# Context values in seven pieces over seven PSUM banks, and one part buffer for each of the eight query units

## The chip, the cores and the metric

The kernel runs on one core of a Trainium2 chip. The core has five engines with instruction queues of their own: TensorE (PE; its weight loads are listed apart as PEld), VectorE (DVE), ScalarE (ACT), GpSimd (POOL) and SyncE (SP), which here only issues DMAs. Engines wait for each other through semaphores. TensorE writes to PSUM, which has eight banks of 512 fp32 values in each of 128 partitions. The metric is the device time of one execution in microseconds (us), less being better.

## What is computed

Two decoder layers over 2048 tokens of width 256, each with self-attention (a state space in the first layer), attention to a context of 1601 rows, and experts; a layer norm follows each. The change touches two places. The first layer's attention to the context takes the tokens themselves as queries and the context as keys and values, with one head:

```
def _L0_xattn_ref(q, k, v, W_out):
    scale = 1.0 / jnp.sqrt(jnp.float32(HEAD_DIM))
    scores = jnp.einsum('bqd,bkd->bqk', q, k) * scale
    attn = jax.nn.softmax(scores, axis=-1)
    out = jnp.einsum('bqk,bkd->bqd', attn, v)
    return jnp.einsum('bsd,ed->bse', out, W_out)
```

The second layer's has sixteen heads of width 16, a causal mask and projections of its own:

```
qh = jnp.einsum('btd,ed->bte', q, w_q).reshape(B, T, N_HEADS, D_HEAD).transpose(0, 2, 1, 3)
...
scores = jnp.einsum('bhqd,bhkd->bhqk', qh, kh) / np.sqrt(D_HEAD).astype(jnp.float32)
if CAUSAL:
    mask = jnp.triu(jnp.ones((T, Tk), dtype=bool), k=1)
    scores = jnp.where(mask[None, None], -jnp.inf, scores)
attn = jax.nn.softmax(scores, axis=-1)
out = jnp.einsum('bhqk,bhkd->bhqd', attn, vh)
```

## The kernel before

The program runs its stages one after the other; the engines meet at the end of each block, and a block ends when the last engine has come to its end. The queues are written out by hand: each engine does its instructions in the order of the code.

**The context stage** (`attend_context`, tiles named `ctx_...`). The output projection is put into the values first: `values` = context x `W_out`, made from the transposed context `keysT` in 13 tiles of 128 context rows (`KT`, the last has 65), D = 256 columns each, in two halves of the contraction (`DB`). Every operand of the attention is kept as a high part and a low part (the difference), so that three products of the faster format stand for one. TensorE's part begins at L770: it waits for the weights, makes the values of eight tiles (`VT`) into the four banks of `scores`, waits for `values_kept`, makes the other five into the same banks, waits until all three pieces are kept, and begins with the scores of the first query tile (`score`, L725). ScalarE copies the keys (L832), then the values (L835, `values_high`) in three pieces, which are eight tiles, four tiles and the last; VectorE forms the low part of the keys (L819) and of the values (L822, `values_low`, its count is `values_kept`). Then sixteen query tiles go by: scores into four banks (`scores`), maximum (L791), softmax (L840), turning through two banks (`turned`, L742, copied at L848 and L801), mixing through two more banks (`mixed`, L749). While one tile is mixed the next one's scores are made. SP loads weights for the next stage meanwhile.

**The heads stage** (`attend_heads`, tiles `heads_...`). In its first block TensorE makes the queries in eight units (two halves of 128 columns, by four groups of 512 tokens) through four PSUM banks, `product` (L1839). Each is cut into three bf16 parts: ScalarE copies the first part (L1850), VectorE forms the rest (L1860), ScalarE copies the second part (L1853), VectorE forms the third (L1863). The parts go to four buffers, `parts`, used twice; SP stores them to DRAM (`store_queries`, L1758), the first four units in this block, and loads the columns of the first four heads back from there (`load_columns`, L1768), four DMAs after unit 1 and eight after unit 3, having waited for the stores (L1808). The stores of units 4 to 7 are issued in the second block (L1973), between loads of the values and of `w_o`. Before ScalarE writes a part buffer for the second time, it waits for the store of the buffer's first content:

```
if n >= B:
    act.wait_ge(parts_stored[n % B], n // B * (len(QUERY_RUNS) * 16))
nc.scalar.activation(parts[n % B][:, 0, :], product[n % B][:], ACT.Identity).then_inc(part1, 1)
```

## Time and profile before

| | us |
|---|---|
| median of three runs | 1939.41 |
| the three runs | 1933.07, 1939.41, 1939.7 |
| the profiled execution | 1930.69 |
| its span, first to last instruction | 1929.0 |

Over the span TensorE is busy for 86%, VectorE for 59%, ScalarE for 46% and GpSimd for 31%; the mean granted clock of TensorE is 0.931. In the views PEclk is that clock as a share of full speed: 1.00 is 2.4 GHz, 0.50 is 1.2 GHz, and a value between is a mean over a stretch in which it changed. A matmul's end is modelled, and matmuls overlap, so the time from one start to the next is what a matmul costs in a row of them. The context stage lies between about 589 and 795 us of the span, the first block of the heads stage between 1197 and 1221.

### The profile page before, as it was taken

How to read it: one execution, taken by the hardware profiler on the slowest of the kernel's cores; microseconds unless marked ns; L12 is line 12 of the kernel's file. 1: busy time of each engine (PE TensorE's matmuls, PEld its weight loads, DVE VectorE, ACT ScalarE, POOL GpSimd, SP SyncE). 2: the span in 40 equal slices, each digit the busy share in tenths (PEclk: the TensorE clock that was granted, in tenths of full speed). 3: DMA queues.
4: the chain of work that ended last, by engine and by line, in shares of the span. 5: the costliest groups of instructions: out<-in, count | busy, mean ns of one | idle time of the engine just before them, and what ended most of it. 6: DMA issues, size and time to landing. Idle time of an engine off the chain costs nothing. (4 is left out here: it accounts for less than half of the span.)

```text
span 1929.0 us, 30462 instructions
## 1 busy us (share of the span) xinstructions
PE 1666.2 (86%) x9899; PEld 1145.8 (59%) x9900; DVE 1131.6 (59%) x2039; ACT 894.0 (46%) x1672; POOL 597.9 (31%) x451
## 2 busy tenths in 40 slices
PE   6989998989876999779999977799998999983693
PEld 3347777777655999659999975233332333352573
DVE  6457687878743444541111116898886888877213
ACT  3477777777503333354344333146564565641111
POOL 0009999999910111013333321110100001000241
PEclk9789999999988999989999997689998999996797
DMA  2005556565606000156777751620202002004264
GB/s 80 3 11 116 121 112 128 108 126 107 125 11 244 0 0 0 40 196 195 231 222 209 225 151 33 205 58 3 60 2 61 2 3 60 2 2 153 73 180 120
DMA packets 93827, 182.25 MB, mean 94 GB/s; under 512 B 14771, under 2 KB 54925, under 8 KB 88189
## 3 DMA queue, kind: packets, MB, share of 16 engines
q1 hardware_dynamic: 67916, 136.89, 22.1%
q0 software_dynamic: 25792, 43.85, 13.0%
q8 instruction: 65, 1.06, 0.2%
q14 instruction: 54, 0.43, 0.1%
HBM read 120.26 MB, written 31.09 MB: 78 GB/s over the span
## 5 line engine op out<-in xcount | busy, mean ns | idle before, releaser
L2136 DVE TENSOR_REDUCE heads_partial<-heads_round 128x1 f32<-128x401 f32 (+11 forms) x715 | 368.6, 576 | 73.3 <-PE heads_round L2038 44.9
L597 POOL TENSOR_TENSOR mamba_read<-mamba_state,mamba_c_all 128x1024 f32<-128x1024 f32 x128 | 323.8, 2736 | 149.0 <-DVE mamba_state L577 147.0
L2120 ACT ACTIVATE heads_probs<-heads_scores 128x1024 f32<-128x1024 f32 (+4 forms) x296 | 259.6, 918 | 209.0 <-PE heads_scores L2068 208.8
L577 DVE TENSOR_TENSOR_SCAN mamba_state<-mamba_decay,mamba_a_log,mamba_ring 128x512 f32<-128x512 f32 x192 | 230.8, 1262 | 58.3 <-ACT mamba_decay L540 33.9
L2038 PE MATMUL heads_round<-heads_k,heads_q 96*128 96x401 bf16 (+11 forms) x715 | 229.9, 363 | 19.3 <-DVEq L2151 9.0
L540 ACT ACTIVATE mamba_decay<-mamba_dt,mamba_rate 128x512 f32<-128x512 f32 x256 | 184.4, 720 | 104.9 <-DVE mamba_state L577 100.5
L484 PEld LDWEIGHTS mamba_ring<-mamba_diag_b,mamba_x 128*128 128x128 f32 x1536 | 180.0, 192 | 26.3 <-issue 22.2
L2038 PEld LDWEIGHTS heads_round<-heads_k,heads_q 96*128 96x128 bf16 x715 | 63.6, 98 | 214.1 <-DVE heads_partial L2136 149.0
L484 PE MATMUL mamba_ring<-mamba_diag_b,mamba_x 128*128 128x128 f32 x1536 | 181.2, 275 | 2.2 <-issue 2.2
L2068 PE MATMUL heads_scores<-heads_q,heads_k 99*128 99x512 bf16 (+4 forms) x592 | 164.4, 360 | 4.8 <-issue 4.8
L496 PE MATMUL mamba_y_ps<-mamba_read,ident 128*128 128x512 f32 x288 | 139.4, 608 | 32.0 <-POOL mamba_read L597 32.0
L2018 POOL TENSOR_SCALAR_AFFINE_SELECT heads_probs<-heads_probs 128x512 f32<-128x512 f32 (+1 forms) x52 | 33.0, 635 | 428.8 <-ACT heads_probs L2120 428.8
L1491 DVE TENSOR_TENSOR route_plain<-route_answer_ps,route_b 128x256 f32<-128x256 f32 x39 | 16.6, 425 | 236.1 <-PE route_answer_ps L1392 236.1
L1381 PEld LDWEIGHTS route_hiddenT_ps<-route_rowsT,route_W 128*128 128x128 f32 x1248 | 147.7, 195 | 3.8 <-issue 1.5
L1381 PE MATMUL route_hiddenT_ps<-route_rowsT,route_W 128*128 128x128 f32 x1248 | 148.3, 278 | 1.3 <-ACT route_rowsT L1432 1.2
L2085 PE MATMUL heads_mixed_ps<-heads_probs,heads_quad_values 128*32 128x512 f32 (+4 forms) x1184 | 144.4, 560 | 1.2 <-POOL heads_probs L2018 1.2
L1392 PE MATMUL route_answer_ps<-route_W,route_hiddenT 128*128 x624 | 141.2, 379 | 1.0 <-DVE route_answer L1495 1.0
L1392 PEld LDWEIGHTS route_answer_ps<-route_W,route_hiddenT 128*128 128x128 f32 x624 | 115.5, 190 | 15.5 <-issue 1.4
L1332 POOL DMA_INDIRECT route_rows_out<-route_answer,route_give x39 | 63.7, 1635 | 139.4 <-DVE route_answer L1495 115.4
L1432 ACT ACTIVATE route_rowsT<-route_turned_ps,route_ln_b,route_ln_g 128x128 f32<-128x128 f32 x78 | 31.5, 454 | 159.4 <-PE route_turned_ps L1373 159.4
L516 ACT ACTIVATE mamba_diag_b<-ident,mamba_b_col 128x128 f32<-128x128 f32 x256 | 98.4, 387 | 1.1 <-PEq L41 1.1
L496 PEld LDWEIGHTS mamba_y_ps<-mamba_read,ident 128*128 128x128 f32 x288 | 49.6, 192 | 73.1 <-POOL mamba_read L597 38.0
(449 smaller groups left out, 2668.1 us busy)
## 6 DMA issues: line engine op xcount, KB each, us to landing
route_W<-in_L_ffn_W_dram SPq DMA_DIRECT2D x39, 1024.0 KB, 5.2
mamba_inner<-mamba_read POOLq DMA_DIRECT2D x56, 512.0 KB, 5.5
mamba_c_all<-mamba_spread SPq DMA_DIRECT2D x64, 256.0 KB, 3.3
heads_q<-heads_q SPq DMA_DIRECT2D x16, 384.0 KB, 5.5
heads_k<-heads_k SPq DMA_DIRECT2D x20, 300.2 KB, 8.5
route_b<-in_L_ffn_b_dram SPq DMA_DIRECT2D x39, 128.0 KB, 3.2
choice_W<-in_L_ffn_W1T_dram SPq DMA_DIRECT2D x8, 512.0 KB, 3.7
choice_W<-in_L_ffn_W3T_dram SPq DMA_DIRECT2D x8, 512.0 KB, 4.5
```

The lines of the kernel that those rows point to most:

```text
L484: last = nc.tensor.matmul(to[:, tb * P:(tb + 1) * P], dtxT(c, tb)[:, m * P:(m + 1) * P], diag_b[k % DIAGS][:, tb, :], start=True, stop=True)
L496: last = nc.tensor.matmul(y_ps[:, m0 + e, :], ident[:], read[p % READS][:, e, :], start=(n == 0), stop=(n == NS - 1), skip_group_check=True)
L540: nc.scalar.activation(decay[u % DECAYS][:], dt[:, m, c * C:(c + 1) * C], ACT.Exp, scale=rate[:, m, n:n + 1]).then_inc(decay_ready, 1)
L577: nc.vector.tensor_tensor_scan(state[p % STATES][:, u % PAIR, :], decay[u % DECAYS][:], ring[:, slot_of_unit[u] % RING, :], carry[:, n, m: ...
L597: nc.gpsimd.tensor_tensor(read[p % READS][:], state[p % STATES][:], c_all[k % 2][:].unsqueeze(1).broadcast_to([P, PAIR, C]), ALU.mult).the ...
L1381: last = nc.tensor.matmul(hiddenT_ps[h][:, f, :], W1[h][:, b, f * P:(f + 1) * P], rowsT[h][:, b, :], start=(b == 0), stop=(b == DB - 1))
L1392: last = nc.tensor.matmul(answer_ps[:, 0:D], hiddenT[h][:, f, :], W2[:, bass.ds(e * FB + f, 1), :].rearrange("p a b -> p (a b)"), start=(f ...
L2038: last = nc.tensor.matmul(to[:, 0:size], queries[h][j][0:ROWS, t * P:(t + 1) * P], keys[h][j][0:ROWS, c0:c0 + size], start=True, stop=not ...
L2068: last = nc.tensor.matmul(scores[p][0:m, e, c:512], keys[h][j][:, k * P:k * P + m], queries[h][j][:, g * GS + c:(g + 1) * GS], start=True, ...
L2085: last = nc.tensor.matmul(mixed_ps[j * VW:(j + 1) * VW, c:512], quad_values[h][0:m, k, j, :], probs[u % 2][0:m, j, c:512], start=(k == 0), ...
L2120: nc.scalar.activation(probs[u % 2][0:m, 2 * p:2 * p + 2, c:512], scores[p][0:m, :, c:512], ACT.Exp, scale=SCALE).then_inc(probs_ready, 1)
L2136: V.reduce_max(partial[:, j * GT + t, c:c + 1], source[:, 0:size], AX_X).then_inc(piece_done, 1)
```

## The change

Values: `VT` becomes 2, and there are seven pieces of two tiles (the last of one), each with a PSUM bank of its own: the four of `scores`, the two of `turned` and the first of `mixed`. TensorE makes all seven without a wait between them. ScalarE copies each piece when it is made, VectorE forms its low part. TensorE waits for four pieces (those in the banks of `scores`) before the first scores, and for all seven before the steps.

Queries: eight buffers `parts` instead of four, each with its own semaphore, so ScalarE doesn't wait for stores. VectorE, which relied on that wait, now waits for the second and third part of unit n - 4 before it writes the rest buffer again. In the second block the wait for all stores is on eight semaphores instead of four. SP's order of stores and loads is the same.

```diff
@@ -660,7 +660,6 @@
     CT = 4
     chunks = [range(c, min(c + CT, KT)) for c in range(0, KT, CT)]
     PRODUCTS = [(0, 0), (0, 1), (1, 0)]
-    VT = 8
     with ExitStack() as ctx:
         def sb(n, shape, dt=F32):
             return ctx.enter_context(nc.sbuf_tensor(f"ctx_{n}", shape, dt))
@@ -687,7 +686,15 @@
         keys_high, keys_low, values_high, query_high = sem("keys_high"), sem("keys_low"), sem("values_high"), sem("query_high")
         mixed_ready, share_ready, added, stats_left = sem("mixed_ready"), sem("share_ready"), sem("added"), sem("stats_left")
         NC = len(chunks)
-        value_pieces = [(0, VT, P), (VT, KT - 1, P), (KT - 1, KT, sizes[-1])]
+        VT = 2
+        places = [scores[:, c:c + 512] for c in range(0, 4 * 512, 512)] + [t[:].rearrange("p a b -> p (a b)") for t in turned] + [mixed[0][:]]
+        pieces = [(v, min(v + VT, KT)) for v in range(0, KT, VT)]
+        assert len(pieces) <= len(places) and (KT - 1) % VT == 0
+
+        def value_piece(n):
+            t0, t1 = pieces[n]
+            r = sizes[t1 - 1]
+            return t0, t1, r, places[n][0:r, 0:(t1 - t0) * D]
 
         def steps(eng, step):
 
@@ -768,19 +775,18 @@
                         mix(k, h, c)
 
                 pe.wait_ge(*w_arrived)
-                for v in range(0, KT, VT):
-                    if v:
-                        pe.wait_ge(values_kept, 1)
-                    for kt in range(v, min(v + VT, KT)):
+                for n, (t0, t1) in enumerate(pieces):
+                    for kt in range(t0, t1):
                         for b in range(DB):
-                            last = nc.tensor.matmul(scores[0:sizes[kt], (kt - v) * D:(kt - v + 1) * D],
+                            last = nc.tensor.matmul(places[n][0:sizes[kt], (kt - t0) * D:(kt - t0 + 1) * D],
                                                     keysT[:, b, kt * P:kt * P + sizes[kt]], wo[:, b, :],
                                                     start=(b == 0), stop=(b == DB - 1))
                     last.then_inc(values_ready, 1)
-                pe.wait_ge(values_kept, 3)
+                pe.wait_ge(values_kept, 4)
                 pe.wait_ge(keys_low, 1 + 2 * (KE - K))
                 score(0, 0, 0)
                 score(0, 0, 1)
+                pe.wait_ge(values_kept, len(pieces))
                 steps(pe, step)
 
             @block.vector
@@ -817,10 +823,10 @@
                         nc.vector.memset(part[:, :, K:KE].bitcast(F32), 0.0).then_inc(keys_low, 1)
                 dve.wait_ge(keys_high, 1)
                 nc.vector.tensor_tensor(keys[1][:, :, 0:K], keysT[:], keys[0][:, :, 0:K], ALU.subtract).then_inc(keys_low, 1)
-                for n, (t0, t1, r) in enumerate(value_pieces):
+                for n in range(len(pieces)):
+                    t0, t1, r, place = value_piece(n)
                     dve.wait_ge(values_high, n + 1)
-                    nc.vector.tensor_tensor(values[1][0:r, t0:t1, :].rearrange("p a b -> p (a b)"),
-                                            scores[0:r, t0 % VT * D:(t0 % VT + t1 - t0) * D],
+                    nc.vector.tensor_tensor(values[1][0:r, t0:t1, :].rearrange("p a b -> p (a b)"), place,
                                             values[0][0:r, t0:t1, :].rearrange("p a b -> p (a b)"), ALU.subtract).then_inc(values_kept, 1)
                 maximum(0, 0)
                 steps(dve, step)
@@ -830,10 +836,10 @@
             def _(act):
                 act.wait_ge(*w_arrived)
                 nc.scalar.activation(keys[0][:, :, 0:K], keysT[:], ACT.Identity).then_inc(keys_high, 1)
-                for n, (t0, t1, r) in enumerate(value_pieces):
-                    act.wait_ge(values_ready, min(n, 1) + 1)
-                    nc.scalar.activation(values[0][0:r, t0:t1, :].rearrange("p a b -> p (a b)"),
-                                         scores[0:r, t0 % VT * D:(t0 % VT + t1 - t0) * D], ACT.Identity).then_inc(values_high, 1)
+                for n in range(len(pieces)):
+                    t0, t1, r, place = value_piece(n)
+                    act.wait_ge(values_ready, n + 1)
+                    nc.scalar.activation(values[0][0:r, t0:t1, :].rearrange("p a b -> p (a b)"), place, ACT.Identity).then_inc(values_high, 1)
 
                 def softmax(k, h):
                     act.wait_ge(negtop_ready, k + 1)
@@ -1749,14 +1755,14 @@
         ones_made = outer.enter_context(nc.semaphore("heads_ones_made"))
         first_loaded = outer.enter_context(nc.semaphore("heads_first_loaded"))
 
-        parts = [keep(f"parts{h}", [P, PARTS, 512], BF16) for h in range(4)]
-        parts_stored = [outer.enter_context(nc.semaphore(f"heads_parts_stored{h}")) for h in range(4)]
+        UNITS_Q = DB * S // 512
+        parts = [keep(f"parts{n}", [P, PARTS, 512], BF16) for n in range(UNITS_Q)]
+        parts_stored = [outer.enter_context(nc.semaphore(f"heads_parts_stored{n}")) for n in range(UNITS_Q)]
 
         def store_queries(sp, n):
-            o, c = n // len(parts) * P, n % len(parts) * 512
+            o, c = n // (S // 512) * P, n % (S // 512) * 512
             for at, part, many in QUERY_RUNS:
-                sp.dma_start(q_dram[o:o + P, at:at + many, c:c + 512],
-                             parts[n % len(parts)][:, part:part + many, :]).then_inc(parts_stored[n % len(parts)], 16)
+                sp.dma_start(q_dram[o:o + P, at:at + many, c:c + 512], parts[n][:, part:part + many, :]).then_inc(parts_stored[n], 16)
 
         def load_queries(sp, quad, h):
             for j in range(QUAD):
@@ -1791,7 +1797,7 @@
                 sem(n) for n in ("product_ready", "part1", "rest1", "part2", "part3", "zeroed"))
             units = [(o, c) for o in range(DB) for c in range(0, S, 512)]
             N = len(units)
-            B = len(parts)
+            B = 4
             assert QUAD * W <= P and N == 2 * B
 
             with nc.Block() as block:
@@ -1845,22 +1851,23 @@
                     for n in range(N + 1):
                         if n < N:
                             act.wait_ge(product_ready, n + 1)
-                            if n >= B:
-                                act.wait_ge(parts_stored[n % B], n // B * (len(QUERY_RUNS) * 16))
-                            nc.scalar.activation(parts[n % B][:, 0, :], product[n % B][:], ACT.Identity).then_inc(part1, 1)
+                            nc.scalar.activation(parts[n][:, 0, :], product[n % B][:], ACT.Identity).then_inc(part1, 1)
                         if n:
                             act.wait_ge(rest1, n)
-                            nc.scalar.activation(parts[(n - 1) % B][:, 1, :], rest[(n - 1) % B][:], ACT.Identity).then_inc(part2, 1)
+                            nc.scalar.activation(parts[n - 1][:, 1, :], rest[(n - 1) % B][:], ACT.Identity).then_inc(part2, 1)
 
                 @block.vector
                 def _(dve):
                     for n in range(N + 1):
                         if n < N:
                             dve.wait_ge(part1, n + 1)
-                            nc.vector.tensor_tensor(rest[n % B][:], product[n % B][:], parts[n % B][:, 0, :], ALU.subtract).then_inc(rest1, 1)
+                            if n >= B:
+                                dve.wait_ge(part2, n - B + 1)
+                                dve.wait_ge(part3, n - B + 1)
+                            nc.vector.tensor_tensor(rest[n % B][:], product[n % B][:], parts[n][:, 0, :], ALU.subtract).then_inc(rest1, 1)
                         if n:
                             dve.wait_ge(part2, n)
-                            nc.vector.tensor_tensor(parts[(n - 1) % B][:, 2, :], rest[(n - 1) % B][:], parts[(n - 1) % B][:, 1, :],
+                            nc.vector.tensor_tensor(parts[n - 1][:, 2, :], rest[(n - 1) % B][:], parts[n - 1][:, 1, :],
                                                     ALU.subtract).then_inc(part3, 1)
 
 
@@ -1970,14 +1977,14 @@
 
                     sp.dma_start(values[:, 0:KT - 1, :], v_dram[:, 0:KT - 1, :]).then_inc(values_loaded, 16)
                     sp.dma_start(values[0:ksize[-1], KT - 1, :], v_dram[0:ksize[-1], KT - 1, :]).then_inc(values_loaded, 16)
-                    for n in range(len(parts), 2 * len(parts)):
+                    for n in range(UNITS_Q // 2, UNITS_Q):
                         store_queries(sp, n)
                     sp.dma_start(w_o[:], w_oT).then_inc(w_o_loaded, 16)
                     for n, piece in enumerate(first):
                         if piece[0] == "minus":
                             minus_to_queries(0, piece[1], 16, n + 1 + ROUND)
                     for stored in parts_stored:
-                        sp.wait_ge(stored, 2 * len(QUERY_RUNS) * 16)
+                        sp.wait_ge(stored, len(QUERY_RUNS) * 16)
                     load_queries(sp, 1, 1)
                     load_keys(sp, 1, 1)
                     groups_of(0, 0)
```

## Rows read from the trace of the kernel before

**Rows 1.** Windows of the context stage: length, busy per engine, PEclk, DMA share, GB/s
```profile
589.00:597.00 8.00, 7.14 (x32) 6.00 (x32) 3.60 (x3) 3.11 (x2) 2.88 (x6) 1.00 0.78 297
...
601.00:606.00 5.00, 4.98 (x12) 3.99 (x13) 0.00 (x0) 0.00 (x0) 0.00 (x0) 0.50 0.97 419
...
611.00:616.00 5.00, 5.00 (x24) 4.11 (x24) 0.00 (x0) 0.00 (x0) 0.00 (x0) 1.00 0.27 105
616.00:620.00 4.00, 0.18 (x3) 0.17 (x2) 1.98 (x2) 1.69 (x2) 1.47 (x3) 1.00 0.00 0
620.00:624.00 4.00, 4.00 (x16) 3.43 (x16) 1.38 (x2) 1.20 (x2) 0.00 (x0) 0.57 0.00 0
624.00:793.00 169.00, 168.02 (x1176) 155.34 (x1175) 77.31 (x138) 53.72 (x92) 19.24 (x39) 1.00 0.00 0
```

**Rows 2.** Waits from 589 to 624 us: total, times, longest us
```profile
PE ctx_scores L776 <- DVE ctx_values_low L822: 4.3, 1, 4.3
...
PE ctx_scores L733 <- DVE ctx_values_low L822: 2.7, 1, 2.7
```

**Rows 3.** Timeline of the context stage's beginning: start, length in us, engine, line
```profile
589.56 2.88 ACT L832 ACTIVATE ctx_keys_high<-ctx_contextT 128x3202 fp32r<-128x3202 f32 x1 [1.87 <-PEq L41]
...
589.58 7.14 PE L776 MATMUL ctx_scores<-ctx_w_outT,ctx_contextT 128*128 128x256 f32 x32 [2.08 <-PEq L41]
...
592.47 3.50 DVE L819 TENSOR_TENSOR ctx_keys_low<-ctx_contextT,ctx_keys_high 128x3202 fp32r<-128x3202 f32 x1 [2.76 <-ACT ctx_keys_high L832]
596.76 1.88 ACT L835 ACTIVATE ctx_values_high<-ctx_scores 128x2048 fp32r<-128x2048 f32 x1 [4.33 <-PE ctx_scores L776]
598.67 2.29 DVE L822 TENSOR_TENSOR ctx_values_low<-ctx_scores,ctx_values_high 128x2048 fp32r<-128x2048 f32 x1 [2.70 <-ACT ctx_values_high L835]
...
601.02 7.25 PE L776 MATMUL ctx_scores<-ctx_w_outT,ctx_contextT 128*128 128x256 f32 x20 [4.29 <-DVE ctx_values_low L822]
...
610.97 0.50 PE L733 MATMUL ctx_scores<-ctx_keys_high,ctx_query_high 128*128 128x512 f32 x1 [2.70 <-DVE ctx_values_low L822]
```

**Rows 4.** Waits from 1197 to 1222 us, heads stage, first block
```profile
ACT heads_parts L1850 <- DMA heads_q<-heads_parts: 6.6, 4, 2.8
```

**Rows 5.** Timeline of the heads stage's first block and the next one's first DMA
```profile
1197.29 15.50 PE L1839 MATMUL heads_product<-xT,late_wq 128*128 128x512 f32 x32 [1.76 <-PEq L41]
...
1217.00 0.60 ACT L1850 ACTIVATE heads_parts<-heads_product 128x512 bf16<-128x512 f32 x1 [1.14 <-DMA heads_q<-heads_parts]
1217.00 3.61 SPq L1768 DMA_DIRECT2D heads_q<-heads_q  x8
...
1218.23 1.47 DVE L1863 TENSOR_TENSOR heads_parts<-heads_rest,heads_parts 128x512 bf16<-128x512 f32 x2
...
1221.43 0.35 SPq L1971 DMA_DIRECT2D heads_values<-heads_v  x1
```

**Rows 6.** Timeline of TensorE in short windows: value matmuls at both clocks
```profile
591.82 2.54 PE L776 MATMUL ctx_scores<-ctx_w_outT,ctx_contextT 128*128 128x256 f32 x11
...
593.76 2.11 PE L776 MATMUL ctx_scores<-ctx_w_outT,ctx_contextT 128*128 128x256 f32 x9
...
602.46 1.91 PE L776 MATMUL ctx_scores<-ctx_w_outT,ctx_contextT 128*128 128x256 f32 x4
...
603.74 1.49 PE L776 MATMUL ctx_scores<-ctx_w_outT,ctx_contextT 128*128 128x256 f32 x3
```

**Rows 7.** Groups by form from 589 to 630 us: count, busy us, mean ns, idle before
```profile
L801 DVE TENSOR_TENSOR ctx_probsT_low<-ctx_turned,ctx_probsT_high 128x512 fp32r<-128x512 f32 x3 | 2.1, 692 | 7.0 <-ACT ctx_probsT_high L848 7.0
...
L848 ACT ACTIVATE ctx_probsT_high<-ctx_turned 128x512 fp32r<-128x512 f32 x3 | 1.8, 598 | 4.8 <-PE ctx_turned L742 4.8
...
L776 PE MATMUL ctx_scores<-ctx_w_outT,ctx_contextT 128*65 128x256 f32 x4 | 1.0, 379 | 0.0
...
L822 DVE TENSOR_TENSOR ctx_values_low<-ctx_scores,ctx_values_high 65x256 fp32r<-65x256 f32 x1 | 0.4, 409 | 0.0
L835 ACT ACTIVATE ctx_values_high<-ctx_scores 65x256 fp32r<-65x256 f32 x1 | 0.4, 370 | 0.0
```

## The prediction

> **What bounds the kernel now.** I read the time by stage, since the chain of waits on the page names only the last stage: first the windows around the two places that the diff touches, then who waited for whom in them, then the timeline.
>
> In the context stage TensorE sets the time. From 624 to 793 us it is busy 168.02 of 169.00 us at granted clock 1.00 [rows 1]: the sixteen query tiles run one after the other, nothing else holds them, and the stage ends when the last is done. So whatever makes the first scores start earlier moves the end of the stage, and all that follows, by as much. Ahead of the first scores TensorE stands still twice, both times for VectorE's split of the values: 4.3 us before its second batch of value matmuls and 2.7 us before the scores [rows 2]. The timeline shows the relay [rows 3]: eight tiles of values from 589.58 to 596.72, ScalarE's copy to 598.64, VectorE's difference to 600.96, TensorE again from 601.02 for the other five tiles (7.25 us), again both halves of the split, and the first scores at 610.97. The second batch is also slow: 20 matmuls took 7.25 us where the first 32 took 7.14, because the granted clock was 0.50 from 601 to 606 and 1.00 from 589 to 597 [rows 1]; the wait came just before the fall.
>
> In the heads stage, first block, ScalarE waits 6.6 us in four waits for stores of the query parts [rows 4]. But it isn't the last to finish: ScalarE and VectorE end at 1219.70 (1218.23 + 1.47), while SP issues its last eight loads from 1217.00 to 1220.61, and the next block begins at 1221.43 [rows 5].
>
> **The change part by part.**
>
> Value matmuls. Number and size stay: 13 tiles, two halves of the contraction, two matmuls of the trace for each, 52. What goes is the wait after the eighth tile. Full clock costs 0.215 us each: eleven took 2.54 us and nine took 2.11, so two cost 0.43 [rows 6]. The first batch's last matmul starts 0.379 us (the mean of its 65-column form, which ran at full clock [rows 7]) before 596.72, at 596.34; the next could start at 596.56, and the 20 that are left run until 596.56 + 20 x 0.215 = 600.86. Clock: this pass began at 1.00 and held it for its whole 7.1 us [rows 1], and with no wait in it I let it hold.
>
> The splits. Seven copies and seven differences instead of three and three. A copy of 128x512 costs 0.598 us and a difference 0.692, both from the same engines out of the same PSUM tiles; the last piece is 65x256, 0.370 and 0.409 [rows 7]. So ScalarE does 6 x 0.598 + 0.370 = 3.96 us and VectorE 6 x 0.692 + 0.409 = 4.56. Two tiles take TensorE 8 x 0.215 = 1.72 us, so both engines keep pace and the splits lie beside the matmuls. VectorE is held until 595.97 (592.47 + 3.50) by the low part of the keys [rows 3]; then four waiting pieces take 4 x 0.70 = 2.8 us, to 598.8, and the others follow as they come: the sixth is complete at about 600.2, so split by 601.5; the last is complete at 601.0, copied by 601.4 and split by 601.9.
>
> The waits. TensorE's wait ahead of the first scores is now for four pieces (banks of the scores): reached at 598.8, 2.1 us before TensorE gets there at 600.86, so it costs nothing; without that cover each us of VectorE's delay beyond 2.1 would be a us of the stage. Behind it are queued only the scores. The wait for all seven pieces comes after the scores, which take until about 605.9; it is met at 601.9. Ahead of it stands the softmax anyway. VectorE's maximum and ScalarE's table load come after the pieces in their queues and are free in time.
>
> So the first scores start at about 600.9 instead of 610.97: 10.1 us earlier. What is late next is the chain scores, maximum, softmax, turn, which stays as it is and is moved whole.
>
> The clock after that. From 620 to 624 us the granted clock was 0.57 [rows 1], as TensorE had waited for the first softmax; (1 - 0.57) / 0.5 x 4 = 3.4 us at half speed cost 1.7 us. That wait stays. Whether the clock falls again there, and for 3.4 us or for the 5 us and more seen from 601 on, isn't in my hands: bounds are a gain of 1.7 and a loss of 0.9 (half of 5.4 less 3.4, rounded off). I take 0.
>
> Heads' part buffers. Without its waits for the stores ScalarE follows the products. TensorE's last product ended at 1212.79 (1197.29 + 15.50); from the last store's landing at 1217.00 the rest took 2.70 us, so it would end at 1215.5, 4.2 us earlier. SP's order is the same in both kernels: it issues the stores of units 0 to 3, waits for their landing, and issues the eight loads that end at 1220.61; the stores of units 4 to 7 are issued in the next block in both [rows 5]. Its waits for the third parts of these units come no later than before, as ScalarE's queue only loses waits. So SP ends the block 0.9 us after the other two before, and 5.1 us after them in the changed kernel: cost and gain 0. The two waits that VectorE gets before it writes a rest buffer again are for work four units old; behind them stand its own difference and, for it, ScalarE's second part, and neither ends the block. SP's four more waits for stores, in the next block, stand ahead of the loads for the second four heads, which nothing in this block reads. Bounds: 0 and a gain of 4.2, if SP were not last; I take 0, as its row is the one that ends the block.
>
> Sum against the profiled execution: 1930.69 us (span 1929.0 and 1.69 around it) less 10.1 is 1920.6. That execution was faster than all three timed runs; the median is 1939.41, and from it the forecast is 1939.41 - 10.1 = 1929.3 us.
>
> **Rivals.**
>
> A, the clock's share is not lasting. If in an ordinary execution of the kernel before the clock doesn't fall at 601, the second batch takes 19 x 0.215 + 0.379 = 4.47 us instead of 7.25, and only 7.3 us are to be had: 1932.1. For it: the fall is the gate's doing and one execution shows it. Against: TensorE was idle 4.3 us there, and after the similar idle time before 620 the clock fell too [rows 1].
>
> B, the heads stage pays as well: 4.2 us more, 1925.1. Needs an end of the block that isn't SP's; [rows 5] speak against it.
>
> C, slower: the long pass gets half clock. In the pass of before the clock stayed at 1.00 [rows 1], though it went through four banks; in the new one TensorE goes through seven. At half speed a value matmul costs 0.42 us (1.91 for four, 1.49 for three [rows 6]), the pass 52 x 0.42 = 21.8 us to 611.4, 0.4 later than now, and the scores' 5.0 us [rows 1] become 10: 5.4 us slower, 1944.8. It decides from the point where 10.1 of the 16.3 us of values and scores run at half clock; below that the change still gains. The Trainium skill (TensorE: Matmul & The Clock Gate, section "A second HAM failure mode: psum-queue depth-cycling") tells of a kernel that went through PSUM banks each iteration, with TensorE idle so briefly and so often between groups that its clock went to and fro. By that rule this rival would come true; the trace so far disagrees for four banks, and here there is no wait between groups that could make such idle time.
>
> D, it doesn't do what it says: the time is taken up again before the end by something that doesn't move with the stage, 1939.4. The only such thing in sight is the load of the next stage's weights, which shares these microseconds; but from 624 to 793 us the DMA share is 0.00 [rows 1], so all had landed 170 us before they are wanted.
>
> **How the numbers follow.** Chances: forecast 0.57, A 0.25, B 0.06, C 0.04, D 0.08. A measurement of this kernel can tell about 0.5% from no change, 9.7 us. The forecast's 10.1 lies right at that bound, so I split its chance: 0.35 faster, 0.22 same. B gives faster, and 0.04 of A where its fall is there in part; the rest of A is same; D is same but for 0.01; C, 0.3% slower, I halve. Faster 0.45, same 0.52, slower 0.03. Low end: 1930.69 - 10.1 - 1.7 = 1918.9, the fast execution with the clock's gain after the softmax. High end: from the slowest run, 1939.70, A's 7.3 less a slower recovery (0.9) and one more stretch of half clock in the new pass as long as that of before (2.7): 1936.0. B and A lie inside; C and D, 0.12, are left out.
>
> **What would show it.** Right: no idle time of TensorE for the values' low part; one run of 52 value matmuls of about 11.3 us at clock 1.00; seven copies and differences of the costs above; the time from the start of the keys' copy to the first scores 11.3 us instead of 21.4 (589.56 to 610.97); in the heads stage no wait of ScalarE for a store, its work done some 4 us earlier, and yet as long from the first product to the next block (24.1 us, 1197.29 to 1221.43). Wrong: a clock below 1.00 in the pass (C), a wait of TensorE for four pieces, a shorter first block of heads (B), or a fall of the clock elsewhere that takes the 10 us back.

## The result

| | time, us (lowest to highest) | ratio to the kernel before (95% interval) |
|---|---|---|
| kernel before, median of 5 runs | 1934.11 (1928.97 to 1939.70) | |
| changed kernel, median of 5 runs | 1918.59 (1917.20 to 1924.18) | 0.9923 (0.9896 to 0.9949) |
| profiled execution of the changed kernel | 1918.91 (span 1917.2) | |

The changed kernel is faster by 0.77% of 1934.11, 14.9 us, with an interval from 9.9 to 20.1 us. The forecast was 10.1 us, at the small end of it; the forecast time, 1929.3, was 10.7 us too high, and the median lies 0.3 us under the low end of the range, 1918.9. The two profiled executions differ by 11.8 us in span.

The head of the page of the changed kernel: span and TensorE's busy time.

```profile
span 1917.2 us, 30472 instructions
...
PE 1661.0 (87%) x9899; PEld 1145.8 (60%) x9900; DVE 1131.8 (59%) x2043; ACT 894.4 (47%) x1676; POOL 598.1 (31%) x451
```

The windows of the context stage, in the columns of [rows 1]:

```profile
591.00:599.00 8.00, 7.88 (x29) 6.69 (x30) 4.89 (x6) 4.67 (x4) 2.87 (x6) 0.79 0.98 387
599.00:604.00 5.00, 5.00 (x26) 4.20 (x24) 1.97 (x3) 1.75 (x3) 0.00 (x0) 1.00 0.97 419
604.00:609.00 5.00, 5.00 (x26) 4.12 (x24) 1.07 (x2) 1.70 (x3) 0.00 (x0) 1.00 0.99 423
609.00:613.00 4.00, 0.18 (x2) 0.11 (x2) 1.98 (x2) 1.69 (x2) 1.46 (x3) 0.86 0.64 279
613.00:617.00 4.00, 4.00 (x14) 3.52 (x15) 1.38 (x2) 1.20 (x2) 0.00 (x0) 0.50 0.34 131
617.00:787.00 170.00, 169.02 (x1176) 156.12 (x1176) 77.33 (x138) 53.69 (x92) 19.19 (x39) 0.99 0.00 0
```

TensorE is busy without a break from the values to the end of the first scores (4 us of idle time come after, before the first softmax, as before). But the clock was below full in the first window: 0.79 over 8 us, where [rows 1] had 1.00 for the 8 us from 589.

Waits of the same stretch (total, times, longest us):

```profile
ACT ctx_values_high L842 <- PE ctx_scores L781: 4.2, 4, 1.3
...
PE ctx_turned L749 <- ACT ctx_contextT L846: 3.8, 1, 3.8
...
DVE ctx_values_low L829 <- ACT ctx_values_high L842: 3.3, 4, 1.0
```

The two waits of TensorE for VectorE [rows 2] are gone. ScalarE and VectorE now wait for the piece ahead of them, which costs nothing.

The timeline, to be read against [rows 3]:

```profile
591.10 2.88 ACT L838 ACTIVATE ctx_keys_high<-ctx_contextT 128x3202 fp32r<-128x3202 f32 x1 [1.87 <-PEq L41]
...
591.12 8.83 PE L781 MATMUL ctx_scores<-ctx_w_outT,ctx_contextT 128*128 128x256 f32 x32 [2.09 <-PEq L41]
...
594.01 3.50 DVE L825 TENSOR_TENSOR ctx_keys_low<-ctx_contextT,ctx_keys_high 128x3202 fp32r<-128x3202 f32 x1 [2.76 <-ACT ctx_keys_high L838]
...
597.42 1.28 DVE L829 TENSOR_TENSOR ctx_values_low<-ctx_scores,ctx_values_high 128x512 fp32r<-128x512 f32 x2
...
599.79 3.62 PE L781 MATMUL ctx_turned<-ctx_w_outT,ctx_contextT 128*128 128x256 f32 x16
...
600.62 0.69 DVE L829 TENSOR_TENSOR ctx_values_low<-ctx_scores,ctx_values_high 128x512 fp32r<-128x512 f32 x1 [1.03 <-ACT ctx_values_high L842]
...
603.24 1.03 PE L781 MATMUL ctx_mixed<-ctx_w_outT,ctx_contextT 128*65 128x256 f32 x4
...
603.92 0.59 PE L740 MATMUL ctx_scores<-ctx_keys_high,ctx_query_high 128*128 128x512 f32 x1
...
604.72 0.42 DVE L829 TENSOR_TENSOR ctx_values_low<-ctx_mixed,ctx_values_high 65x256 fp32r<-65x256 f32 x1
```

All 52 value matmuls follow on each other: 32 for the score banks, 16 for `turned`, four for `mixed`, and the scores begin at 603.92. VectorE's fourth piece ends at 601.31 (600.62 + 0.69), 2.6 us before TensorE needs it. From the start of the keys' copy to the first scores it is 12.8 us (591.10 to 603.92) instead of 21.4.

The splits by form (busy us, mean ns, idle before), against [rows 7]:

```profile
L829 DVE TENSOR_TENSOR ctx_values_low<-ctx_scores,ctx_values_high 128x512 fp32r<-128x512 f32 x4 | 2.7, 686 | 1.2 <-ACT ctx_values_high L842 1.2
L842 ACT ACTIVATE ctx_values_high<-ctx_scores 128x512 fp32r<-128x512 f32 x4 | 2.4, 598 | 4.2 <-PE ctx_scores L781 4.2
...
L829 DVE TENSOR_TENSOR ctx_values_low<-ctx_mixed,ctx_values_high 65x256 fp32r<-65x256 f32 x1 | 0.4, 420 | 0.0
...
L842 ACT ACTIVATE ctx_values_high<-ctx_mixed 65x256 fp32r<-65x256 f32 x1 | 0.4, 382 | 0.3 <-PE ctx_mixed L781 0.3
```

The heads stage, first block, against [rows 5], and ScalarE's waits there, against [rows 4]:

```profile
1190.00 13.97 PE L1845 MATMUL heads_product<-xT,late_wq 128*128 128x512 f32 x32 [1.76 <-PEq L41]
...
1195.65 3.43 SPq L1765 DMA_DIRECT2D heads_q<-heads_parts  x6
...
1205.24 1.47 DVE L1870 TENSOR_TENSOR heads_parts<-heads_rest,heads_parts 128x512 bf16<-128x512 f32 x2
...
1208.39 3.61 SPq L1774 DMA_DIRECT2D heads_q<-heads_q  x8
1212.82 0.35 SPq L1978 DMA_DIRECT2D heads_values<-heads_v  x1
...
1213.13 0.27 PE L2045 MATMUL heads_round<-heads_k,heads_q 96*128 96x128 bf16 x1 [9.16 <-DVEq L2158]
```

```profile
ACT heads_parts L1854 <- PE heads_product L1845: 8.7, 8, 4.0
```

ScalarE's four waits for stores are gone; what it waits for now is products. VectorE's last part ends at 1206.71, SP's last load is issued at 1212.00, and the next block's first matmul comes at 1213.13: 17.5 us after SP's first store (1195.65), as against 17.3 before (1204.48 to 1221.75).

Stretches of the profiles of all kernels run, from the first start of each, in us. Keys: start of the keys' copy to the first scores. Block: SP's first store of query parts to the second block's first matmul. Heads' scores: the same store to the first scores of the heads. Loop: that first matmul to the first turning of the attended rows. The experiments behind the rows follow.

| kernel | keys | block | heads' scores | loop |
|---|---|---|---|---|
| before | 21.4 | 17.3 | 56.5 | 486.7 |
| before, again | 21.4 | 17.4 | 56.1 | 489.9 |
| heads' part alone | 22.1 | 17.3 | 56.1 | 487.4 |
| before, gap filled | 18.7 | 17.2 | 56.0 | 482.4 |
| values' part alone | 12.8 | 17.4 | 56.0 | 487.0 |
| values' part alone, again | 12.8 | 17.3 | 56.0 | 485.1 |
| changed | 12.8 | 17.5 | 56.1 | 483.3 |
| changed, again | 12.8 | 17.3 | 56.1 | 483.1 |
| changed, third | 12.8 | 17.3 | 55.9 | 487.0 |
| small pieces in four banks | 14.1 | 17.4 | 56.1 | 487.5 |
| big piece, further banks | 13.1 | 17.3 | 56.0 | 485.7 |
| all loads later | 12.8 | 12.1 | 53.3 | 489.5 |
| loads by unit | 12.8 | 12.1 | 50.7 | 484.5 |
| loads by unit, four buffers | 12.8 | 16.3 | 55.1 | 485.7 |

### The profile page after: what moved, and what is told of

It is laid out like the page before. It is cut to its first block and busy times, and to the rows that moved or that the text cites. A ratio compares the mean times of both kernels' runs of the same rounds, so it can differ in the third digit from the quotient of the medians.

```text
span 1917.2 us, 30472 instructions
## 1 busy us (share of the span) xinstructions
PE 1661.0 (87%) x9899; PEld 1145.8 (60%) x9900; DVE 1131.8 (59%) x2043; ACT 894.4 (47%) x1676; POOL 598.1 (31%) x451
## 3 DMA queue, kind: packets, MB, share of 16 engines
q0 software_dynamic: 25792, 43.85, 13.1%
```

## The experiments

**Each half alone.** The values' part of the diff with the heads stage as before, run twice; and the heads' part with the values as before.

> The values' part of the change alone; the heads stage has its four part buffers back. Theory S (only the value pass pays, SP ends the first block of the heads stage): as the whole change, some 8 to 10 us under the kernel before, ratio about 0.9955 to 0.992; from the start of the keys' copy to the first scores 11.3 to 12.9 us instead of 21.4; in the heads block ScalarE waits some 6 us for stores again, and from SP's first store of query parts to the first DMA of the next block it takes 17 us, as before (16.95) and as after the whole change (17.17). Theory H (the heads' buffers pay the 4 to 5 us by which the whole change went further than forecast): 4 to 5 us slower than the whole change, and that stretch of the heads block longer than with eight buffers.

> The values' part alone once more. Its first comparison gave 0.9957, the whole change's three gave 0.9923, 0.9941 and 0.9924, and the heads' part alone 1.0006, with the same 17.1 us from SP's first store to the next block in all of them. Theory S: the difference between these is where the clock fell in each execution; this run comes between 0.992 and 0.996, its heads loop anywhere from 483 to 490 us, and the stretch of the heads block is 17.1 us. Theory H2 (the buffers pay some 4 us in company of the values' change): ratio 0.9957 again or above, and a heads loop at 487 us or above.

Measured: 0.9957 (0.9941 to 0.9973) and 0.9935 (0.9910 to 0.9959). The stretch to the first scores is that of the whole change (12.8 in both), the heads block is too (17.4 and 17.3). This speaks for theory S; theory H2 fell, with a lower ratio the second time and a loop of 485.1. The two comparisons of one and the same kernel differ as much as it differs from the whole change, so a few us for the buffers can't be read from the totals either way; the rows of the block decide.

> The heads' part of the change alone; the values are made as before. Theory S: no change, ratio 1.000 within 0.25%; ScalarE's waits for stores are gone and ScalarE and VectorE end the first block some 4 us earlier, but from SP's first store to the first DMA of the next block it takes 17 us as before. Theory H: 4 to 5 us faster, ratio about 0.9975, and the stretch shorter by about as much.

Measured: 1.0006 (0.9993 to 1.0020). The end of its first block:

```profile
1216.71 1.47 DVE L1864 TENSOR_TENSOR heads_parts<-heads_rest,heads_parts 128x512 bf16<-128x512 f32 x2
...
1219.71 3.61 SPq L1768 DMA_DIRECT2D heads_q<-heads_q  x8
1224.15 0.35 SPq L1972 DMA_DIRECT2D heads_values<-heads_v  x1
...
1224.46 0.27 PE L2039 MATMUL heads_round<-heads_k,heads_q 96*128 96x128 bf16 x1 [9.03 <-DVEq L2152]
```

VectorE is done at 1218.18, SP issues until 1223.32. VectorE ends 11.1 us after SP's first store (1207.12) instead of 15.2, and the buffers bring no time: theory S. That SP ends the block is what these rows look like; moving SP's loads, below, tests it.

**The same kernels again.** No edit: the kernel before once more, the changed one twice more.

> The kernel before once more, for a second profile. If the clock's falls belong to the schedule, the pass of the first 32 value matmuls has clock 1.00 again, the second batch 0.50 at its start, and 21.4 us from the keys' copy to the first scores. If they depend on when the execution begins, the first pass, the second batch or the stretch after the first softmax differ by some us, the stretches without TensorE in them (the splits, SP's 17 us in the heads block) agree within 0.3 us, and the sum over the kernel differs by several us between two executions of the same program.

> The changed kernel once more, for more runs and a second profile. Theory S: 8 to 10 us under the kernel before (ratio 0.992 to 0.996), and what the first comparison showed beyond that was where TensorE's clock fell in those executions: from the keys' copy to the first scores 11.3 to 12.9 us, from SP's first store of query parts to the next block's first DMA 17 us, and a heads loop (first maximum piece to the turning of the attended rows) that differs by some us from the 483.3 of the first profile, as it did between the two profiles of the kernel before (486.8 and 489.9). Theory H (a lasting gain of 15 us): ratio 0.9923 again and 483 us again.

> The changed kernel a third time, to compare these two with on the same chip. First scores of the heads 56 us after SP's first store, ratio to the kernel before 0.992 to 0.996; where TensorE's clock falls in the context stage's beginning tells whether 11.3 us (full clock over the whole pass) can be had from the keys' copy to the first scores, or 12.8 us again.

Measured: the kernel before against itself 1.0015 (1.0001 to 1.0030), so 0.15% can't be told from nothing here, though the interval leaves 1 out. The changed kernel 0.9941 (0.9917 to 0.9965) and 0.9924 (0.9908 to 0.9941), 11.4 and 14.7 us. The kernel before had its fall of the clock in the same place in both profiles (21.4 us to the first scores), as the first branch of its expectation says, and yet other stretches moved, as the second says. For the changed kernel all three ratios lie in theory S's range, 0.992 to 0.996; of theory H's two signs, 0.9923 and a loop of 483 us, one came in each of the later runs, and never both. The block agrees within 0.2 us in the table; the loop, the same code in all of them, took 483.1 to 487.0 us in the three profiles of the changed kernel and 486.7 and 489.9 in the two of the kernel before. Much of that is one stretch, the fourteenth 20 us of the loop (columns as in [rows 1]): the kernel before, run again,

```profile
1487.10:1507.10 20.00, 13.60 (x65) 4.92 (x65) 8.30 (x18) 5.63 (x8) 2.15 (x4) 0.57 0.50 137
```

and the changed kernel:

```profile
1473.10:1493.10 20.00, 17.77 (x94) 6.73 (x95) 12.44 (x22) 8.35 (x11) 2.54 (x4) 0.69 0.28 77
```

The clock was 0.57 and 0.69. It isn't the same in two executions of one program either: 0.61 and 0.57 in the two of the kernel before, 0.59 in the third of the changed one.

**What the clock had to do with the old gap.** The kernel before, with matmuls into an unused bank where TensorE would wait:

```diff
                     if v:
+                        for _ in range(5):
+                            for b in range(DB):
+                                nc.tensor.matmul(mixed[1][0:P, 0:D], keysT[:, b, 0:P], wo[:, b, :],
+                                                 start=(b == 0), stop=(b == DB - 1))
                         pe.wait_ge(values_kept, 1)
```

> The kernel before, with 20 value matmuls more into an unused bank while TensorE would wait for the first split (work whose result nobody reads). Theory S with the clock as part of it: TensorE's clock stays at 1.00 over what was the gap, the second batch of 20 matmuls takes 4.5 us instead of 7.25, and the first scores come 18.6 us after the start of the keys' copy instead of 21.4; ratio about 0.9985. Rival (the second batch is slow because of the weights' DMA that runs at the same time, with a DMA share of about 1): it stays at about 7 us, and the time is the same as before.

Measured: 0.9970 (0.9955 to 0.9986), 18.7 us to the first scores. Windows of the gap and of the second batch, and their matmuls:

```profile
595.00:599.20 4.20, 4.20 (x20) 3.45 (x19) 2.25 (x1) 1.88 (x1) 0.00 (x0) 1.00 1.17 503
599.20:604.00 4.80, 4.67 (x21) 3.50 (x20) 0.04 (x1) 0.09 (x1) 0.00 (x0) 1.00 0.98 423
```

```profile
594.84 4.48 PE L775 MATMUL ctx_mixed<-ctx_w_outT,ctx_contextT 128*128 128x256 f32 x20
...
599.29 4.58 PE L780 MATMUL ctx_scores<-ctx_w_outT,ctx_contextT 128*128 128x256 f32 x20
```

The second batch took 4.58 us at clock 1.00 with the DMA share at 0.98, so the 7.25 us of [rows 3] were the clock after the gap and not the DMAs. Rival A's 2.8 us, here 2.7, are a real part of what the change saves. The comparison gives 5.8 us, but its interval, 2.7 to 8.7, holds this alone. In the profile there is more, outside this stage: its loop took 482.4 us, and the fourteenth stretch had clock 0.87:

```profile
1476.70:1496.70 20.00, 18.77 (x115) 7.56 (x116) 16.17 (x37) 10.01 (x13) 2.54 (x4) 0.87 0.32 82
```

**Small pieces or further banks.** First the seven pieces in the four score banks:

```diff
+                    if n >= 4:
+                        pe.wait_ge(values_kept, n - 3)
                     for kt in range(t0, t1):
...
-                pe.wait_ge(values_kept, 4)
+                pe.wait_ge(values_kept, len(pieces))
```

> The change with its seven small pieces, but only in the four banks of the scores: pieces 5 to 7 go into banks 1 to 3 again, each after the wait for the split of the piece that was there, and the first scores wait for all seven. Theory F (small pieces are what pays, the further banks little): TensorE finds the splits done or nearly so, and only the end costs, where the scores wait for the last split, about 1.0 us; 12.5 to 14 us from the keys' copy to the first scores, and a ratio to the kernel before within 0.1% of the whole change's. Theory P (the eight banks are what pays): the stall at the fifth piece and the one before the scores come back, 4 us or more between them, and the clock may fall in them; 16 us or more.

Then all 13 tiles without a wait, with the first eight split as one piece:

```diff
-        VT = 2
-        places = [scores[:, c:c + 512] for c in range(0, 4 * 512, 512)] + [t[:].rearrange("p a b -> p (a b)") for t in turned] + [mixed[0][:]]
+        places = [scores[:]] + [t[:].rearrange("p a b -> p (a b)") for t in turned] + [mixed[0][:]]
+        pieces = [(0, 8), (8, 10), (10, 12), (12, KT)]
...
-                pe.wait_ge(values_kept, 4)
+                pe.wait_ge(values_kept, 1)
```

> The other half: the further banks, but the first eight tiles still split in one piece of 2048 columns, then two pieces of two tiles and the last one; the first scores wait for the big piece alone. Theory F2 (either half alone takes the wait out): TensorE makes all 13 tiles in one run of 11.3 to 13 us; the big piece is copied while the five last tiles are made and its difference ends about when TensorE arrives (copy 1.88, difference 2.29 after the eighth tile, so 4.2 us against 4.3 us of matmuls); 11.3 to 13.2 us to the first scores. Rival: the difference of the big piece ends late enough to be a wait of a us or more, 14 us or more.

Measured: 0.9945 (0.9926 to 0.9965) with 14.1 us to the first scores, and 0.9953 (0.9938 to 0.9968) with 13.1. In four banks one wait of TensorE is left, the one before the scores:

```profile
PE ctx_scores L740 <- DVE ctx_values_low L830: 0.9, 1, 0.9
```

With the big piece VectorE's difference ends at 608.40 (606.11 + 2.29), and TensorE, whose last value matmul ends at 608.49 (607.46 + 1.03), goes on at 608.46 without a gap:

```profile
606.11 2.29 DVE L827 TENSOR_TENSOR ctx_values_low<-ctx_scores,ctx_values_high 128x2048 fp32r<-128x2048 f32 x1 [4.39 <-ACT ctx_values_high L840]
...
607.46 1.03 PE L779 MATMUL ctx_mixed<-ctx_w_outT,ctx_contextT 128*65 128x256 f32 x4
...
608.46 0.50 PE L738 MATMUL ctx_scores<-ctx_keys_high,ctx_query_high 128*128 128x512 f32 x1
```

Theories F and F2: of the 8.6 us to the first scores, small pieces alone give 7.3 and further banks alone 8.3. Further banks alone take both waits out, as VectorE's big difference ends just when TensorE arrives; small pieces alone leave 0.9 us.

**What the eight buffers were waiting for.** SP's wait for three stores and its eight loads of columns go from the end of the first block to the start of the second:

```diff
-                    for h in range(1, B):
-                        sp.wait_ge(parts_stored[h], len(QUERY_RUNS) * 16)
-                    load_columns(sp, GS, 2 * GS, stack_loaded[0])
-                    load_columns(sp, 2 * GS, S, stack_loaded[0])
...
+                    for stored in parts_stored[1:4]:
+                        sp.wait_ge(stored, len(QUERY_RUNS) * 16)
+                    load_columns(sp, GS, 2 * GS, stack_loaded[0])
+                    load_columns(sp, 2 * GS, S, stack_loaded[0])
                     sp.dma_start(values[:, 0:KT - 1, :], v_dram[:, 0:KT - 1, :]).then_inc(values_loaded, 16)
```

> The changed kernel, with SP's wait for the stores of units 1 to 3 and its eight loads of columns put from the end of the heads stage's first block to the start of the second. Theory S (SP ended that block, which is why the eight buffers brought nothing): the block now ends with VectorE, 11 us after SP's first store, and the next block's first instruction of TensorE comes 12 us after that store instead of 17.4, so the heads stage ends some 5 us earlier and the time is 4 to 5 us under the changed kernel. Rival (TensorE then waits in the second block for the columns, or SP's later DMAs set the time there): the next block begins earlier, but the first scores of the heads come as long after the first store as before (about 56 us), and the time is the same as the changed kernel's.

Measured: 0.9919 (0.9889 to 0.9948). The block takes 12.1 us instead of 17.3 to 17.5, so SP did end it. But the heads' first scores come only 2.7 us earlier (53.3 instead of 56.0), between theory S and its rival, as TensorE has a new wait, for the columns:

```profile
PE heads_round L2045 <- DMA heads_q<-heads_q: 4.2, 1, 4.2
```

So the loads are cut by unit, with a semaphore for unit 1's, which were stored long before:

```diff
+                    sp.wait_ge(parts_stored[1], len(QUERY_RUNS) * 16)
+                    load_columns(sp, GS, 2 * GS, second_loaded)
                     sp.dma_start(values[:, 0:KT - 1, :], v_dram[:, 0:KT - 1, :]).then_inc(values_loaded, 16)
...
+                    for n in range(2, 4):
+                        sp.wait_ge(parts_stored[n], len(QUERY_RUNS) * 16)
+                        load_columns(sp, n * GS, (n + 1) * GS, stack_loaded[0])
...
                         if n and g == 1 and first[n - 1][1] == 0 and kind == "max":
+                            pe.wait_ge(second_loaded, QUAD * 16)
+                        if n and g == 2 and first[n - 1][1] == 1 and kind == "max":
                             pe.wait_ge(stack_loaded[0], LOADS * 16)
```

> The changed kernel, with SP's loads of columns put behind the first block of the heads stage and cut by unit: unit 1's columns at once at the start of the second block with a semaphore of their own, the values, then those of units 2 and 3, each after its store; TensorE waits for unit 1's columns at the second group of maximum pieces and for the others at the third. When all columns were moved together TensorE waited 4.2 us in the second block, and the heads' first scores came 53.2 us after SP's first store of query parts instead of 56.0. Theory S (SP ended the block and nothing else did): TensorE starts the second block 12 us after the first store, no wait for columns, first scores 51 us after it, 5 us under the changed kernel, ratio to the kernel before about 0.991 to 0.992. Rival (SP's queue takes it back, as its later DMAs, the negated maxima among them, come after four DMAs more): a new wait of TensorE for the loads, first scores at 53 us or more.

> The same order of loads, with the values' change, but with the four part buffers of the kernel before. Theory S: ScalarE waits for stores again, and with SP's loads out of the way it is now ScalarE and VectorE that end the block, 15.2 us after the first store, so TensorE starts the second block 16 us after it instead of 12, first scores at 55 us: some 4 us slower than with eight buffers. Rival (the buffers are worth nothing in any order): 12 us and 51 us, as with eight.

Measured: 0.9891 (0.9872 to 0.9910), 1913.96 us, on a chip where the changed kernel had 1921.60; with four buffers 0.9930 (0.9907 to 0.9952), 1920.93. With eight buffers the block ends with VectorE:

```profile
1200.61 4.03 SPq L1766 DMA_DIRECT2D heads_q<-heads_parts  x6
...
1204.15 1.47 DVE L1867 TENSOR_TENSOR heads_parts<-heads_rest,heads_parts 128x512 bf16<-128x512 f32 x2
...
1206.33 1.73 SPq L1775 DMA_DIRECT2D heads_q<-heads_q  x4
...
1206.64 0.22 PE L2047 MATMUL heads_round<-heads_k,heads_q 96*128 96x128 bf16 x1 [3.76 <-DVEq L2162]
```

With four, ScalarE's waits for stores are back, and VectorE and the next block are 4 us later after the first store (1194.37 there, 1194.56 with eight):

```profile
ACT heads_parts L1853 <- DMA heads_q<-heads_parts: 6.6, 4, 2.9
```

```profile
1208.17 1.47 DVE L1866 TENSOR_TENSOR heads_parts<-heads_rest,heads_parts 128x512 bf16<-128x512 f32 x2
...
1210.35 1.73 SPq L1775 DMA_DIRECT2D heads_q<-heads_q  x4
...
1210.66 0.26 PE L2046 MATMUL heads_round<-heads_k,heads_q 96*128 96x128 bf16 x1 [7.97 <-DVEq L2161]
```

12.1 and 50.7 us against 16.3 and 55.1: theory S; once SP is out of the way, the eight buffers are worth 4.2 us at the block's end and 4.4 at the first scores; the prediction's bound for them was 4.2. The version with eight buffers is faster than both kernels: its slowest run took 1917.31 us, the fastest of the changed kernel on that chip 1919.35. The medians there differ by 7.6 us, of which the rows show 5.4, at the heads' first scores.

## Why the prediction was right or wrong

**The wait's end: right in mechanism, its size too large.** TensorE runs through all seven pieces and into the scores without a wait. The step that missed is the clock in the pass, "Full clock costs 0.215 us each" with "Clock: this pass began at 1.00 and held it": the first 32 matmuls took 8.83 us instead of 7.14, at clock 0.79 over their window, so 12.8 us to the first scores instead of 11.3, and 8.6 us saved instead of 10.1. The low clock lay in the first 4 us of the pass (0.57). All nine profiles of kernels with the seven-bank pass have it, with 12.8 to 13.1 us to the first scores, and so have the small pieces in four banks (0.57) and the heads' part alone, whose values are made as before: there the first batch took 8.83 us too, the second 6.27 instead of 7.25, and it was 22.1 us instead of 21.4. So neither the further banks nor the small pieces are needed for it. Both profiles of the kernel before and the one with the gap filled had 1.00 there. Why the clock was low at the start in the others isn't settled.

**The splits: right.** 0.598 and 0.686 us for 512 columns, 0.382 and 0.420 for the last piece, against 0.598, 0.692, 0.370 and 0.409. VectorE's fourth piece came 2.6 us before its use; forecast 2.1.

**The clock after the softmax, "I take 0": a loss outside its bound.** From the first scores to the end of the stage (the next norm's first instruction) it took 186.1 us (603.92 to 790.00) instead of 184.9 (610.97 to 795.86): 1.2 us lost where the bound was 0.9; the clock was 0.50 from 613 to 617. Up to the first matmul of the routing stage 1.2 us came back (10.3 us instead of 11.5), and in the routing stage 1.1 us went again (25.7 us instead of 24.6 from there to its value products). Their first line before, and then in the changed kernel:

```profile
831.92 1.08 PE L1073 MATMUL route_banks<-heads_wv,ctx_contextT 128*128 128x256 f32 x4
```

```profile
826.03 8.34 PE L1079 MATMUL route_banks<-heads_wv,ctx_contextT 128*128 128x256 f32 x36
```

From the keys' copy to there it is 234.9 us (591.10 to 826.03) instead of 242.4 (589.56 to 831.92). The net gain is 7.4 us, not the 8.6 of the first scores. It repeats: 242.4 in both profiles of the kernel before, 234.9 to 235.3 in all nine with the seven-bank pass.

**The heads' buffers: right, 0.** SP ended the block 5.3 us after VectorE (forecast 5.1), and the half alone is 1.0006. The prediction's own sign, 24.1 us from the first product to the next block's first DMA, came out at 22.8 (1190.00 to 1212.82), which by itself would have spoken for rival B. But the difference lies ahead of SP's first store, where the products ran at a higher clock (see the total); from that store on nothing was won.

**The total.** The forecast put 10.1 us of gain in one place and none elsewhere. That place gives 7.4 us, and the comparisons give 11 to 15 us for the changed kernel, in two of three with an interval that lies above 7.4, and 8 to 13 for the values alone. The two profiles of before and after differ by 11.8 us in span. What lies between is in code that the change doesn't touch: the changed kernel came to the context stage 1.5 us later, took 1.4 us less from the routing stage's value products to the heads' products, 1.5 less from there to SP's first store (5.7 us instead of 7.2), and 3.4 less in the heads' loop. The stretch to SP's first store goes with the granted clock. Before, and in the changed kernel:

```profile
1197.00:1200.00 3.00, 2.71 (x4) 1.19 (x5) 0.00 (x0) 0.00 (x0) 2.48 (x6) 0.50 0.59 166
```

```profile
1190.00:1193.00 3.00, 3.00 (x7) 1.41 (x8) 0.38 (x1) 0.60 (x1) 2.73 (x6) 1.00 0.68 190
```

It took 5.7 us in all three profiles of the changed kernel and both of the values alone, at clock 1.00, and 7.2 and 8.7 in the two of the kernel before, at 0.79 and 0.65. But it took 8.7 and 8.6 us at 0.65 and 0.66 in two kernels with the same new values, all loads later and loads by unit with four buffers, so the new values don't settle it. The loop took 488 us on average in three profiles with the old values (before, again, heads' part alone) and 485 in the five of the changed kernel and the values alone; the two kernels with one half of the values' change had 487.5 and 485.7, and the one with the gap filled 482.4. That the change shifts where the clock falls later on, and so gains more than its 7.4 us, is a guess that these numbers allow and don't show: how the rest comes about stays open. The forecast time was high also because it stood on the median of three runs, 1939.41; later medians of the kernel before were 1933.8 to 1936.8.

**The rivals.** A was half right: the clock's fall is worth 2.7 us, but both profiles of the kernel before have it, and the heads' part alone has a smaller one. B fell in this kernel and came true as soon as SP's loads were moved. C came true in a small part: half clock at the start of the pass cost 1.7 us (8.83 less 7.14), where C needed it for 10.1 of 16.3 us. After that the pass ran at 1.00, from 599 to 609 us, through the last three banks of the values and the four of the scores. The Trainium skill (TensorE: Matmul & The Clock Gate, section "A second HAM failure mode: psum-queue depth-cycling") tells of a clock that goes to and fro where TensorE goes through PSUM banks and is idle briefly and often between groups; here it isn't idle between groups, and from 599 to 609 us the trace shows no such swing. D fell: the time was not taken up again before the end.

## What to carry to other kernels

When a producer waits for a two-engine split of what it made, cut the pieces so that the split of one fits under the making of the next; then spare banks add little (here 1.3 us), and where there are banks enough small pieces add little (0.3 us). Before giving an engine buffers to run ahead, look which queue ends the block: here it was the DMA issues on SP, and the buffers paid their 4 us only after those were moved. Where the clock falls and rises with the gaps, cost a stretch at both clocks, and take the gain of one stage from its own rows, followed until it no longer changes: the runs of the kernel before on one chip lie between 1924.9 and 1939.6 us, which is more than this gain.

## What was not expected

Filling TensorE's gap with matmuls that nobody reads made the kernel before 0.3% faster (0.1 to 0.5%), for which the 2.7 us that it saves ahead of the first scores are enough at the low end. The same program's heads loop took 486.7 us in one profile and 489.9 in another. Its granted clock in one 20 us stretch was between 0.57 and 0.87 over the kernels here, with 54 to 115 matmuls done in it.
